# An attention block on eight cores: the last read of x moved ahead of a store, and the last output tile in two pieces

## The edit

The second read of x for the last half image is issued directly in front of the store of the half image before it, where it was issued directly behind it. It waits, as before, for the store that last read its half of `y`. The last output tile is computed, added and stored in two pieces of 256 columns: the first piece in the first half of `ps_out`'s second bank, the second in a bank of `ps_scores` that the scores have left. The last half image so has three pieces (512, 256 and 256 columns) with a semaphore count, a residual and a store each.

```diff
+        LAST_PIECES = [(0, slice(0, BANK), ps_out[:, 0]),
+                       (1, slice(0, BANK // 2), ps_out[:, 1, 0:BANK // 2]),
+                       (1, slice(BANK // 2, BANK), ps_scores[:, 1, 0:BANK // 2])]
...
                 done, last_chunk = divmod(g - PV_LAG, QB)
+                if last_chunk == 0 and done == HALF_IMAGES - 1:
+
+                    load_again(done)
                 if last_chunk == 0 and done >= 1:
                     store(done - 1)
-                if last_chunk == 1 and 0 <= done < HALF_IMAGES:
+                if last_chunk == 1 and 0 <= done < HALF_IMAGES - 1:
                     load_again(done)
             half = HALF_IMAGES - 1
-            for t in range(CT):
-                sp.wait_ge(y_ready, CT * half + t + 1)
-                sp.dma_start(out_half[half // HALVES, half % HALVES, :, t], y[:, half % 2, t]
+            for n, (t, cols, _) in enumerate(LAST_PIECES):
+                sp.wait_ge(y_ready, CT * half + n + 1)
+                sp.dma_start(out_half[half // HALVES, half % HALVES, :, t, cols], y[:, half % 2, t, cols]
                              ).then_inc(stored[half % 2], DMA_INC)
             sp.wait_ge(stored[0], DMA_INC * B)
-            sp.wait_ge(stored[1], DMA_INC * (B - 1 + CT))
+            sp.wait_ge(stored[1], DMA_INC * (B - 1 + len(LAST_PIECES)))
...
+            def last_residual():
+                half = HALF_IMAGES - 1
+                dve.wait_ge(again_loaded[half % 2], DMA_INC * (half // 2 + 1))
+                for n, (t, cols, bank) in enumerate(LAST_PIECES):
+                    dve.wait_ge(last_piece_done, n + 1)
+                    here = y[:, half % 2, t, cols]
+                    nc.vector.scalar_tensor_tensor(here, bank, out_b[:, t:t + 1], here,
+                                                   ALU.add, ALU.add).then_inc(y_ready, 1)
+
             def residual(half):
-                last = half == HALF_IMAGES - 1
                 dve.wait_ge(again_loaded[half % 2], DMA_INC * (half // 2 + 1))
-                if not last:
-                    dve.wait_ge(pv_done, half + 1)
+                dve.wait_ge(pv_done, half + 1)
                 for t in range(CT):
-                    if last:
-                        dve.wait_ge(last_tile_done, t + 1)
...
-            residual(HALF_IMAGES - 1)
+            last_residual()
...
-            def chunk_product(dst, half, m, t):
+            def chunk_product(dst, half, m, t, cols=slice(0, BANK)):
                 chans = slice(t * P, (t + 1) * P)
                 at = value_place(half // HALVES, m // 2)
                 return split_product(dst, (val_hi[:, at, m % 2, chans], val_lo[:, at, m % 2, chans]),
-                                     (pT_hi[:, half % HALVES, m], pT_lo[:, half % HALVES, m]), m == 0, m == KB - 1)
+                                     (pT_hi[:, half % HALVES, m, cols], pT_lo[:, half % HALVES, m, cols]),
+                                     m == 0, m == KB - 1)
...
                 pe.wait_ge(y_ready, CT * (half - 1))
-                for t in range(CT):
+                for t, cols, bank in LAST_PIECES:
                     for m in range(KB):
-                        last = chunk_product(out_banks(half)[:, t], half, m, t)
-                    last.then_inc(last_tile_done, 1)
+                        last = chunk_product(bank, half, m, t, cols)
+                    last.then_inc(last_piece_done, 1)
```

More of the change, by code:

```diff
@@ L181, in attention_block @@
         pv_done = sem("pv_done")
-        last_tile_done = sem("last_tile_done")
+        last_piece_done = sem("last_piece_done")
         y_ready = sem("y_ready")
```

## What the kernel has to compute

```python
h = group_norm(x, norm_w, norm_b)                       # x: (32, 256, 32, 32)
qkv = jnp.einsum('oc,bchw->bohw', qkv_w, h)
q, k, v = jnp.split(qkv, 3, axis=1)                     # each to (B, N, C) or (B, C, N), N = 1024
attn = jnp.einsum('bnc,bcm->bnm', q, k) * C ** (-0.5)
attn = jax.nn.softmax(attn, axis=-1)
out = jnp.einsum('bnm,bmc->bnc', attn, v)
proj = jnp.einsum('oc,bchw->bohw', proj_w, out) + proj_b[None, :, None, None]
return x + proj
```

## The kernel as it stood

| | |
|---|---|
| device time, median of 3 runs | 254.33 us (254.24 to 255.18) |
| the profiled execution: span of its slowest core, core 6 | 252.4 us |
| spans of the 8 cores in it | 249.7 to 252.4 us; cores 1, 6 and 7: 252.1, 252.4, 252.0 |
| TensorE, VectorE, ScalarE busy | 94%, 69%, 52% of the span |
| granted TensorE clock, 231 to 248 us | 1.00 of full speed |
| a store of 512 KB, issue to landing, median | 5.8 us |
| the last two stores, 256 KB each, issue to landing | 2.4 and 2.6 us |
| transfers behind the last stores' issues | 0.52 MB between about 249.65 and 251.2 us |

### Its profile

The page is one execution under the profiler, slowest core; times in us unless marked ns, Lnnn a source line. Parts: engine busy times, 40 slices in busy tenths (PEclk is TensorE's granted clock), DMA queues, the critical chain, the costliest instruction groups (busy, mean ns, idle before and its releaser), DMA issues.

```text
span 252.4 us, 3483 instructions; the slowest of 8 cores (249.7 to 252.4 us)
## 1 busy us (share of the span) xinstructions
PE 236.9 (94%) x1108; PEld 195.1 (77%) x1108; DVE 174.9 (69%) x249; ACT 131.2 (52%) x173; POOL 11.7 (5%) x13
## 2 busy tenths in 40 slices
PE   6378999998999999999999999999999999999992
PEld 6356788875888888888888888888888888888781
DVE  2448688899887675968787875969556855587302
ACT  0044458888657446565556536664555645562100
POOL 0010013720000100000000100000000000000000
PEclk9779999999999999999999999999999999999999
DMA  5910006488472409871574318361674267448553
GB/s 131 296 72 1 0 3 149 78 226 214 63 190 47 122 1 207 229 177 54 114 207 74 108 15 221 99 138 31 134 198 81 90 143 186 91 120 206 86 115 134
DMA packets 16785, 30.63 MB, mean 121 GB/s; under 512 B 1664, under 2 KB 3712, under 8 KB 16768
## 3 DMA queue, kind: packets, MB, share of 16 engines
q1 hardware_dynamic: 16768, 30.42, 50.5%
HBM read 9.44 MB, written 4.19 MB: 54 GB/s over the span
## 4 chain that ended last, share of the span: by engine, by line
PE 69%; DMA 11%; DVE 6%; issue 5%; ACT 3%; SPq 3%; DVEq 1%; ACTq 0%
PE ps_scores L597 10%; PE ps_scores L599 10%; PE ps_scores L598 9%; PE ps_out L597 9%; PE ps_out L599 8%; PE ps_out L598 8%; DMA y<-x 6%; PE ps_task L597 5%; PE ps_task L598 4%; PE ps_task L599 4%; DMA x_sb<-x 3%; DMA moved<-flipped 2%; SPq L310 2%; PE ps_scores L696 2%; ACT probs L392 1%
## 5 line engine op out<-in xcount | busy, mean ns | idle before, releaser
L489 DVE TENSOR_REDUCE neg_max<-ps_scores 128x1 f32<-128x1024 f32 x32 | 39.1, 1221 | 33.2 <-PE ps_scores L599 33.2
L392 ACT ACTIVATE probs<-ps_scores,neg_max 128x1024 f32<-128x1024 f32 x32 | 35.7, 1115 | 50.1 <-DVE neg_max L489 50.0
L597 PE MATMUL ps_scores<-h_hi,mix_hi 128*128 128x512 f32 x128 | 50.3, 393 | 2.4 <-DVE mix_lo L478 2.3
L399 ACT ACTIVATE probs<-probs,row_inv 128x1024 f32<-128x1024 f32 x32 | 36.9, 1154 | 25.8 <-DVE row_inv L494 25.8
L599 PE MATMUL ps_scores<-h_hi,mix_lo 128*128 128x512 f32 x128 | 50.2, 393 | 0.0
L598 PE MATMUL ps_scores<-h_lo,mix_hi 128*128 128x512 f32 x128 | 50.1, 392 | 0.0
L597 PE MATMUL ps_out<-pT_hi,val_hi 128*128 128x512 f32 x112 | 44.5, 398 | 0.3 <-DVE pT_lo L484 0.3
L599 PE MATMUL ps_out<-pT_hi,val_lo 128*128 128x512 f32 x112 | 44.1, 394 | 0.0
L598 PE MATMUL ps_out<-pT_lo,val_hi 128*128 128x512 f32 x112 | 44.0, 393 | 0.0
L484 DVE TENSOR_TENSOR pT_lo<-moved,pT_hi 128x1024 fp32r<-128x1024 f32 x32 | 38.1, 1195 | 3.2 <-ACT pT_hi L364 3.2
L512 DVE STREAM_TRANSPOSE flipped<-probs 128x1024 f32<-128x1024 f32 x32 | 39.5, 1234 | 0.8 <-ACT probs L399 0.8
(11 more groups left out here) (68 smaller groups left out, 253.6 us busy)
## 6 DMA issues: line engine op xcount, KB each, us to landing
moved<-flipped SPq DMA_DIRECT2D x60, 256.0 KB, 4.6
y<-x SPq DMA_DIRECT2D x8, 512.0 KB, 7.7
out<-y SPq DMA_DIRECT2D x7, 512.0 KB, 5.8
x_sb<-x SPq DMA_DIRECT2D x2, 1024.0 KB, 7.2
x_sb<-x SPq DMA_DIRECT2D x4, 256.0 KB, 5.0
y<-x SPq DMA_DIRECT2D x1, 1024.0 KB, 10.1
moved<-flipped SPq DMA_DIRECT2D x8, 128.0 KB, 3.0
flipped<-qkv_w SPq DMA_DIRECT2D x1, 512.0 KB, 7.8
```

The lines of the kernel that those rows point to most:

```text
L392: nc.scalar.activation(probs[:, s].rearrange("p (d j a) -> p d j a", d=QUARTERS, a=Q), by_quarter, ACT.Exp, bias=neg_max[:, s:s + 1], accu ...
L399: nc.scalar.mul(probs[:, s], probs[:, s], row_inv[:, s:s + 1]).then_inc(scaled, 1)
L489: nc.vector.tensor_reduce(neg_max[:, g % 2:g % 2 + 1], ps_scores[:, g % 2], AX_X, ALU.max, negate=True).then_inc(max_ready, 1)
L597: nc.tensor.matmul(dst, w_hi, m_hi, start=start, stop=False)
```

## Measured

Change in run time: -0.74%.

The kernel is faster by about 0.7%: 252.68 us (252.38 to 252.96, 6 runs) against 254.51 us for the kernel before beside it (253.39 to 255.18, 6 runs); the ratio is 0.9926, with an interval of 0.9906 to 0.9946. A later session of the same pair gave 0.9937 (0.9918 to 0.9956). A few executions of 272 to 280 us, in which cores showed granted clocks down to 0.81, are left out of the ratios, of run-by-run comparisons and of all that is worked out from core spans.

A forecast was written before the change was run, and what follows sets the result against it. The slowest core's end was held bound by both the late read of x and TensorE's last product. Terms +0.15, -0.95 and -0.55 gave -1.35 us there, -1.2 for the kernel: 253.1 us, range 252.4 to 253.9.

The forecast's parts named there:

- Where the read starts and lands: Last second read of x, put ahead of the store: starts near 236.3 us, lands by about 244, leaves the path.
- TensorE pays 0.15 us for short products: Last tile on TensorE: 48 products of 256 columns at 0.12 us, 5.76 us for 5.6, +0.15.
- The rival: Last tile: weight loads of 0.19 us no longer hide, 9.1 us for 5.6, kernel 256.6 us; slower had chance 0.04.
- One residual in place of two: Behind TensorE's end: one 256-column residual of about 0.45 us in place of 1.41 us for two, -0.95.
- The last store: Last store's issue to kernel's end: 128 KB store takes 2.35 us where it took 2.9, -0.55.
- Which core sets the time: Slowest core gains 1.35 us; core 1, 0.3 us shorter with TensorE's end as late, then leads: -1.2 for the kernel.

## Review

### Why the prediction was right, and what it missed

The forecast was 253.1 us, faster by 1.2 us, with even chances for more and less than 0.5%. The measured time is 252.68 us, 1.83 us under the kernel before beside it (254.51 us), and 2.04 us under it in a later session (254.65 to 252.61; the ratio of that session, 0.9937, makes it 1.6). The direction and the mechanism held; the size was too small by the medians, though the forecast's ratio of 0.9953 (253.1 to 254.33) lies inside the interval of the later session (0.9918 to 0.9956) and just outside that of the first (0.9906 to 0.9946). One term of the sum was twice what was measured, and one step of the argument failed.

**The main cause is that the last second read of x was waited for.** It stood behind a store that itself waited for a residual, so on the eight cores of one profile it landed between 1.1 us before TensorE's end and 0.8 us after it, 4.5 to 6.4 us after tile 0 was complete, and on six of the eight cores both residuals ran in one stretch at the end. With the read moved alone the kernel took 253.37 us, a ratio of 0.995 (0.993 to 0.997), and in a second session 0.9955 (0.9938 to 0.9972): some 1.1 to 1.3 us of the whole. With the last tile in pieces alone, the read left late, it took 254.85 us, ratio 1.0007: nothing. And with the read kept late and in full, but nothing dependent on it before the kernel's last wait (the last residual left out x and added other data that were already on the chip), it took 253.09 us, ratio 0.9946. So it is the wait and not the traffic. The pieces pay only behind an early read, 0.75 us more by the medians of one session (253.36 to 252.61); that there is a gain is clear, its size is not, since the forecast's terms, as measured, give some 0.3 us (0.27 for the residual and 0.2 for the store, less 0.15 for the short products).

Point by point:

- **Where the read starts and lands: right at the start, cautious at the landing.** Forecast: issue near 236.3 us, when the earlier store has landed, and landing by about 244. Measured on the slowest core: issue at 236.30, 5.0 us, to 241.3. The forecast used the 7.0 to 7.8 us of reads beside a store. The landing is less far ahead of its need than it looks: tile 0 is complete at about 241.7, and in the profiles of the read moved alone and of the second run of the whole change some cores' first residual did wait for the read, until 241.7 to 242.3, far ahead of TensorE's end near 247.
- **TensorE pays 0.15 us for short products: right.** From the first to the end of the last product the last tile took 5.92 us (241.55 to 247.47) where it had taken 5.77. The rival, in which weight loads of 0.19 us each set the pace of half-length products and the time becomes 256.6 us, is refuted by the products starting 0.12 us apart.
- **One residual in place of two: right.** Forecast 0.45 us for 256 columns, measured 0.48; in the mean of the cores, TensorE's end to the last residual's end fell from 1.48 to 0.59 us, by 0.89, where -0.95 was forecast for one core.
- **The last store: mis-sized.** The term was -0.55 us, taken from one core that ended 3.0 us behind its last residual; six of the eight cores of the same profile took 2.39 to 2.68. The mean of the cores was 2.61 and became 2.34, -0.27. With the pieces kept and one store of 256 KB in place of two of 128 KB, the stretch from the last residual's end to the span's end was 2.42 us, against 2.19 with the whole change in the same session. Halving the bytes of the last store took off only 0.23 us of 2.4. This agrees with the Trainium skill, "DMA: Bandwidth & Descriptors", section "Anatomy of one DMA", which gives a DMA issued by GpSimd about 2.0 us whatever its size plus its bytes at 436 GB/s: an estimate from it is 0.3 us for the 128 KB left out, against the 0.23 us measured here, where SyncE issues the stores.
- **Which core sets the time: this step failed.** The forecast took 1.35 us off the slowest core of one profile, held that core 1, 0.3 us shorter and with TensorE's end as late, then leads, and came to 1.2 us for the kernel. That reads one execution as if it were all of them, and reads core 1 wrongly: its last product ended at 248.43 us (248.03 + 0.40), 0.55 after that of the slowest core at 247.88. With the forecast's own terms behind it, core 1 would end at about 251.6, and the kernel would gain 0.8 us. Measured were 1.8 and 2.0. Core 1's last product, and then core 7's last product, its last read in the chain of waits, and its residuals, all in the profile of before:

```profile
248.03 0.40 PE L599 MATMUL ps_out<-pT_hi,val_lo 128*128 128x512 f32 x1
```

```profile
246.25 0.40 PE L599 MATMUL ps_out<-pT_hi,val_lo 128*128 128x512 f32 x1
```

```profile
240.33 7.07 DMA y<-x
```

```profile
247.56 1.41 DVE L523 SCALAR_TENSOR_TENSOR y<-ps_out,norm_vectors,y 128x512 f32<-128x512 f32 x2 [7.78 <-DMA y<-x]
```

Core 7 had finished its products at 246.65 us, 1.8 us before core 1, and yet ended at 252.0, 0.1 us before core 1, since its read landed at 247.40. With the last tile in pieces alone, which leaves the read where it was, the four slowest cores (252.7 to 253.3 us) were exactly the four with the longest wait, 5.3 to 5.7 us behind TensorE's end. The metric takes the worst of eight cores in each execution, so the wait's spread counts, and not only its mean. The core spans of the timed runs show it: in one session the median of the mean over the cores fell from 251.71 to 250.18 us, 1.53, and that of the slowest core from 253.1 to 251.0, 2.1. The slowest core stood above the mean of its execution by 1.3 to 1.4 us (medians of two sessions) in the kernel before and by 1.5 with the pieces alone; by 0.9 to 1.0 with the read moved alone, 0.9 with the read late but nothing waiting for it, 0.8 to 0.9 with the whole change, and 0.7 with the whole change but one last store. So some 0.5 us go wherever the wait is gone, and stay where it is kept. The forecast put this term at nothing.

That the time fell inside the stated range is in part luck: the last store's term was 0.3 us too large, the narrower spread of 0.5 us was missing, and the two errors have opposite signs.

The terms of the mean explain 1.16 us in the first pair of profiles (4.09 to 2.93) and the timed runs' mean shows 1.53; the 0.4 between them is open. It lies on the side of the kernel before: the mean span in its profile is 251.30 us, 0.4 below the median of 251.71 in the timed runs, and that of after is 250.15, against 250.18. The profiled execution of before was on the short side (15 of the 47 timed ones were shorter in the mean of the cores); what the others had more of is not shown.

### What to carry to other kernels

When one queue issues both stores and reads, look at what a read stands behind: if that is a store that waits for the previous result, the read's start is tied to work it doesn't need; put it where its own buffer comes free. Splitting the last tile is worth what the profile shows behind the last product, and only once nothing else is waited for there; alone, here, it was worth nothing that could be measured. Where the metric is the slowest of several cores, measure the stretch from the main engine's end to the span's end on every core: its mean and its spread over the cores both count, and the one core that was slowest in one profile shows neither.

### What the runs showed of the hardware

- On the eight cores the read of 512 KB took 6.0 to 7.7 us from issue to landing when it was issued right behind a store of the same size (the profile of before), and 3.9 to 5.2 us in the profile of after, where it started when an earlier store had landed, though another read was still in flight (on the slowest core until about 239.5). What else ran differed too, so the cause of the 2 us or more was not isolated.
- Moving that read into the stretch of another didn't make the kernel lose anything that can be seen: the residual of the half image before began 0.3 us later in the mean of the cores (238.55 for 238.25), TensorE's end stayed at 247.2 us in the mean, and nothing at the end waits for that residual.
- The kernel's last store, issued by SyncE, took 1.7 to 2.4 us from issue to landing on the eight cores with 128 KB (the profile of after) and 2.0 to 2.2 us with 256 KB (the read moved alone): half the bytes, nearly the same time.
